# Turning the last row maxima ahead of both halves of the concatenated heads

**Profiler page.** One profiled execution on the slowest core, in us unless ns is written; L12 is line 12 of the kernel. 1 busy time (PEld: TensorE's weight loads), 2 busy tenths in 40 slices (PEclk: granted clock), 3 DMA queues, 4 the chain that ended last, 5 costly groups with the idle time before them and its releaser, 6 DMA issues. The chain is left out here.

```text
span 2826.6 us, 35612 instructions
## 1 busy us (share of the span) xinstructions
PE 2229.2 (79%) x11811; PEld 1427.5 (51%) x11872; DVE 1519.3 (54%) x3206; ACT 937.9 (33%) x1256; POOL 666.6 (24%) x602
## 2 busy tenths in 40 slices
PE   0658888887688882999993578888889823699997
PEld 0224444444476772888883233333333323588886
DVE  7435555554355553555553567777676333455553
ACT  0012222223411110455552024445544611355553
POOL 2111000110133333344442100000000026354443
PEclk9879999999899996999997769999998955799999
DMA  4434442333121111234323623333231051243422
GB/s 135 89 61 76 77 76 57 61 58 54 55 88 41 45 38 50 58 75 105 67 26 90 121 43 62 76 75 67 61 75 24 2 152 31 62 104 68 104 30 26
DMA packets 132634, 188.22 MB, mean 67 GB/s; under 512 B 36846, under 2 KB 82318, under 8 KB 128272
## 3 DMA queue, kind: packets, MB, share of 16 engines
q1 hardware_dynamic: 101776, 156.45, 24.9%
q0 software_dynamic: 30720, 29.99, 7.2%
HBM read 120.50 MB, written 69.60 MB: 67 GB/s over the span
## 5 line engine op out<-in xcount | busy, mean ns | idle before, releaser
L573 DVE TENSOR_REDUCE b_row_max<-banks 128x1 f32<-128x512 f32 x512 | 334.7, 687 | 114.2 <-PE banks L688 100.8
L493 ACT ACTIVATE b_probs<-banks 128x1024 f32<-128x1024 f32 x256 | 254.8, 1026 | 292.8 <-PE banks L724 291.5
L570 DVE TENSOR_REDUCE a_row_max<-banks 128x2 f32<-128x512 f32 (+1 forms) x256 | 147.8, 619 | 201.5 <-PE banks L682 199.7
L493 ACT ACTIVATE a_probs<-banks 128x1024 f32<-128x1024 f32 x128 | 130.5, 1025 | 362.1 <-PE banks L717 362.0
L688 PE MATMUL banks<-b_k_stack,b_q_stack 48*128 48x512 f32 x512 | 222.7, 530 | 27.4 <-DVE b_row_max L573 23.7
L688 PEld LDWEIGHTS banks<-b_k_stack,b_q_stack 48*128 48x128 f32 x512 | 85.9, 197 | 245.3 <-DVE b_row_max L573 219.2
L1304 PE MATMUL banks<-n_rowsT,n_fc_parts 128*128 128x512 f32 x768 | 183.7, 395 | 2.1 <-DVE n_rowsT L1204 2.1
L1304 PE MATMUL banks<-m_rowsT,m_fc_parts 128*128 128x512 f32 x768 | 182.3, 393 | 2.1 <-DVE m_rowsT L1204 2.1
L1224 DVE TENSOR_TENSOR n_hid_parts<-n_hidT,n_hid_parts 128x512 fp32r<-128x512 f32 x128 | 88.7, 693 | 167.0 <-ACT n_hid_parts L1186 167.0
L1319 PE MATMUL banks<-n_hid_parts,n_fc_parts 128*128 128x512 f32 x768 | 178.3, 391 | 0.0
L1319 PE MATMUL banks<-m_hid_parts,m_fc_parts 128*128 128x512 f32 x768 | 178.1, 391 | 0.0
(11 more groups left out here) (234 smaller groups left out, 3845.6 us busy)
## 6 DMA issues: line engine op xcount, KB each, us to landing
qk_parts<-a_parts SPq DMA_DIRECT2D x32, 512.0 KB, 2.8
m_fc<-in_fc SPq DMA_DIRECT2D x16, 1024.0 KB, 7.5
qk_parts<-b_parts SPq DMA_DIRECT2D x32, 512.0 KB, 2.8
n_fc<-in_fc SPq DMA_DIRECT2D x16, 1024.0 KB, 7.3
a_q_stack<-qk_parts SPq DMA_DIRECT2D x96, 128.0 KB, 6.3
a_k_stack<-qk_parts SPq DMA_DIRECT2D x96, 128.0 KB, 9.4
b_q_stack<-qk_parts SPq DMA_DIRECT2D x96, 128.0 KB, 4.4
b_k_stack<-qk_parts SPq DMA_DIRECT2D x96, 128.0 KB, 7.1
```

Of the source, the lines that this page charges most:

```text
L493: act.activation(probs[:, r % 2, s, :], psum[:, 2 + 2 * (n % 2):4 + 2 * (n % 2), :].rearrange("p a c -> p (a c)"), ACT.Exp, scale=SCALE).t ...
L570: ins = dve.tensor_reduce(row_max[:, i, h + odd:h + odd + 3:2], scores, AX.X, ALU.max)
L573: ins = dve.tensor_reduce(row_max[:, i, h:h + 1], psum[:, k % 2, :], AX.X, ALU.max)
```

**Timings so far.**

| | us |
|---|---|
| median of three runs | 2828.58 |
| lowest and highest run | 2822.84, 2831.18 |
| profiled execution, its own time | 2828.36 |
| its span | 2826.6 |
| PE busy | 2229.2 (79%) |
| DVE busy | 1519.3 (54%) |
| ACT busy | 937.9 (33%) |
| POOL busy | 666.6 (24%) |

**Reference program.**

```python
scores = jnp.einsum('bqhd,bkhd->bhqk', q, k) * scale      # 16 heads of 16
scores = jnp.where(mask[None, None], scores, jnp.finfo(scores.dtype).min)  # first attention only
probs = jax.nn.softmax(scores, axis=-1)
out = jnp.einsum('bhqk,bkhd->bqhd', probs, v).reshape(b, s, -1)
return out @ wo
```

**Patch.** In the list of steps, the last turning of the row maxima, N 3, goes ahead of G 0; before, it stood between G 0 and G 1. All three engines follow the new order. Nothing else is changed.

```diff
-    return plan + [("G", 0, 0), ("N", TPS - 1, 1), ("G", 1, 0), ("W", 0, 0), ("W", 1, 0)]
+    return plan + [("N", TPS - 1, 1), ("G", 0, 0), ("G", 1, 0), ("W", 0, 0), ("W", 1, 0)]
```

**After the run.** The kernel needs nearly the same time, 0.49% more.

| | median us | runs |
|---|---|---|
| before | 2829.76 | 11 |
| changed | 2844.78 | 11 |

The ratio changed to before is 1.0049, 95% interval [1.0033, 1.0065]: slower by about 14 us (0.0049 x 2829.76). The profiled execution of the changed kernel has a span of 2841.7 us, 15.1 us above the 2826.6 us before. TensorE's mean granted clock was 0.893 there and 0.901 before.

A forecast was written before the change was run, and what follows sets the result against it. The seam was taken as bound by the maxima's wait for VectorE's negated maxima. Six second-attention seams at 0.65 us paid 4 us, the first attention nothing: +4 us, 2832 us, range 2825 to 2840.

The forecast's parts named there:

- The maxima are not turned sooner: Seam between sequences: the last maxima wait for VectorE's negated maxima (1.11 us idle), so they and the row transfers come no earlier.
- The output product starts later by one half's turning, and six seams of the second attention pay 4 us: Second attention's seams: first half now behind the maxima, output product 0.45 to 1.0 us later; 6 x 0.65 = 4 us.
- The first attention pays nothing, because its scores wait for the row transfers anyway: First attention's seven seams: TensorE waited 1.86 us for row transfers after the output product, more than the delay; no cost.
- The time is 2832 us, for the idle piece is only a rival with a small chance: Whole kernel: 2832 us, 0.83 within 0.3%; 0.13 for slower by over 0.3%, idle piece the strongest way to that.
- the +4 us of the chain alone: Forecast's whole sum: output product later at six second-attention seams, 6 x 0.65 = 4 us, nothing in the first attention.
- the rival: Idle 2.3 us before maxima slows second-attention output products by 1.6 us, 7 x 1.6 = 11 us, about 2844 us; slower: 0.13.

**Why the prediction was wrong.**

**Main cause.** In the changed kernel TensorE's granted clock stands more at the lower of its two levels, 1.2 instead of 2.4 GHz, partly on work that TensorE is bound by; the later output product adds the smaller part. On one chip the runs of the changed kernel took 2849.8 us on average at a mean granted clock of 0.8925, those of the kernel before 2830.7 us at 0.9007. In the 51 runs of the kernel before that the ratios on two chips use, the time falls by about 18 us for each 0.01 of mean granted clock (19 us on one chip, 14 on the other). The difference of 0.0082 is then worth 12 to 16 of the 19 us. That is an estimate from what goes together, and it leaves 3 to 7 us for the longer chain.

What the change does ahead of this is to leave TensorE idle in one piece before the last maxima: 2.1 to 2.3 us, where before it was 0.5 and 0.9 to 1.1 us in the second attention, with the first half's turning between, and 1.5 us in the first. Two runs keep the new order, and with it the late output product, and fill that wait with turnings that feed nothing. With the first half repeated the mean granted clock was 0.901 (before, on that chip: 0.899); with both halves repeated it was 0.906 (changed kernel 0.893, before 0.901), and the kernel took 2825.53 us, the changed one 2849.69 us and the one before 2833.05 us. So idle time at this place costs clock and time. That it accounts for all that the change lost is not shown: the filling also removes low clock that the kernel before had at the same seams, and with one half repeated the time did not clearly come back.

The Trainium skill, "TensorE: Matmul & The Clock Gate", section "HAM oscillation — how this bites in real kernels", describes a kernel whose waits for transfers between bursts of matmuls throttle TensorE again and again. The traces agree in kind: in 8 us behind the maxima at one seam the granted clock was 0.58 in the changed kernel, 0.57 before and 1.00 with the wait filled by both halves.

**"The maxima are not turned sooner": right.** They wait for VectorE's negated maxima. From the start of the last scores of the first pass to the turning of the maxima it took 2.6 us in the first attention in both orders, and 2.8 us in the second attention's even-numbered sequences, also in both.

**"The output product starts later by one half's turning, and six seams of the second attention pay 4 us": right in size.** From the turned maxima to the next scores, summed over the seven seams of the second attention, the two traces with the old order there have 52.5 and 49.5 us, the three with the new order 54.4, 55.9 and 56.2 us: 4.5 us more on average (55.5 - 51.0). This sum holds some clock as well. At full clock the start of the output product moved from 1.40 to 1.96 us behind the maxima. The prediction let the product before run until 1826.55 us at the seam that it read; the row gives 1820.65 + 5.99 = 1826.64 us, which changes nothing in its sum.

**"The first attention pays nothing, because its scores wait for the row transfers anyway": not confirmed.** That slack was sized from one seam with 1.86 us; in the trace before six seams had 0.8 to 3.8 us of it and one had none. In the first trace of the changed kernel three had some and four none, in the second five and two. At the seam that had 1.86 us, with a slow turning of both halves (1.92 us), the output product started 2.74 us behind the maxima instead of 1.39. The sum of the seams is 57.1 to 58.7 us in three traces, against 52.5 and 58.5 us in two with the old order, too wide a spread to tell. With the new order in the first attention alone the kernel took 1.0006 of the time before, interval [0.9977, 1.0034]. Its runs averaged 5.1 us more at a clock lower by 0.0036, worth 6 to 7 us at 18 us for 0.01, so no cost of the chain is seen there; with the new order in the second attention alone it was 8.4 us more at a clock lower by 0.0024, which leaves 4 us.

**"The time is 2832 us, for the idle piece is only a rival with a small chance": the step that failed.** The forecast's sum has no term for the clock: it is the +4 us of the chain alone. By the estimate above the lower clock was worth 12 to 16 of 19 us on one chip. The prediction saw the idle piece of 2.3 us and priced what it might do, but held it unlikely, and put its price in the wrong place. It expected a slower output product at each seam. That product was already slow before (5.3 to 6.8 us in the second attention, 3.72 us at full clock), and it did not get slower: its seven durations add up to 41.6 and 39.3 us in the old order, to 39.7, 39.4 and 40.2 us in the new one. The clock's part of the loss shows in the traces between the seams, in code that is the same. From the first scores to the next turning of the last maxima, over seven sequences of the second attention, the old order took 500.8 and 500.9 us, the new one 505.0, 510.4 and 507.1 us: 6.6 us more on average. In the sequences away from the ends of both attentions a low-clock stretch stood between the seams in 2 of 20 cases with the old order and in 10 of 30 with the new one. Such a stretch makes the same work longer: in the first attention 72.1 to 73.9 us between two seams, where it is 70.5 to 70.8 us without. That the idle piece before the maxima brings these stretches is not shown: with it cut as before they stood in 3 of 10 cases, with it all but filled in 5 of 10, then mostly behind waits of 2.9 to 3.3 us for the row transfers. The time came near the 2844 us that the prediction had given the rival, but not by the way that it had named: that agreement is luck.

**The sum as measured.** In the second attention +4.5 us at the seams and +6.6 us between them; in the first +2.6 us at the seams (58.1 - 55.5) and +1.2 us between (484.2 - 483.0). That is +14.9 us, beside the measured 0.0049 x 2829.76 = 14 us, but each average is of two and three traces with spreads of several us, so the agreement is partly luck.

**A shorter chain does not pay either.** With both halves turned ahead of the maxima the output product started 0.1 to 0.4 us behind them, and the second attention's seams took 40.4 instead of 52.5 us. Yet the kernel took 1.0046 of the time before, [1.0017, 1.0075]. The gain became a wait for the row transfers of up to 5.1 us in the first attention, with a granted clock of 0.66 in 8 us around its end; its stretches between seams grew from 483.6 to 500.0 us. Both the chain and the place of the idle pieces have to be counted.

**What stays open.** How exactly the 14 us split between the longer chain and the clock, and which idle piece brings which low-clock stretch. With the first half turned once more ahead of the maxima, so that the pieces before the maxima are as before and only the chain is longer, the time was 1.0017 of before, interval [0.9989, 1.0046]: about 5 us for the chain by the ratio, 10 us by the medians (2843.04 to 2833.18 us). It took this at a mean granted clock as high as before, 0.901 beside 0.899, so the 18 us for 0.01 do not hold across kernels with repeated turnings. The 24 us of the run with both halves repeated are not the share of the change, as it also removes low clock that the kernel before had. Why the low clock shows between the seams in some sequences and not in others was not tried; in the traces of the old and the new order such a stretch came mostly after a seam with a long one, in those with filled waits also after seams at full clock.

**What to carry to other kernels.**

A small independent piece of TensorE work that runs while TensorE waits is not free to move: before taking it out of a wait, read the idle piece that is left and the granted clock behind it, and look for low clock on all TensorE-bound work that follows, not only on the next instruction. Where a seam shows a clock below 1, filling its waits with work, even repeated work, is worth a trial before any shortening of the chain. Starting something earlier helps only if what it waits for last comes earlier; here the maxima waited for VectorE in either order.

**What the runs showed of the hardware that had not been expected.**

- Idle pieces of 2.1 to 2.3 us next to a few short turnings left the clock at its lower level over much of the output product, and so did pieces of 0.5 and 0.9 to 1.1 us. With the pieces at 0.5 to 0.6 and 0.3 to 0.7 us in the second attention, the output product ran at full clock at all seven seams, 3.72 us each, against 5.1 to 6.8 us in two traces of the changed kernel and 5.3 to 6.8 us in that of the kernel before.
- Repeated turnings that feed nothing made the kernel 24 us faster than the same order without them, and not measurably slower than the kernel before (0.9991, [0.9965, 1.0017]).
- One and the same kernel took about 18 us less for each 0.01 more of mean granted clock, over 51 runs between 2817.29 and 2854.91 us.
- A low-clock stretch can move instead of going away: with both halves turned early, and in the first attention also with both halves repeated, it left the output product and came behind a wait of 2.9 to 5.1 us for the row transfers (granted clock 0.66 and 0.59 in 8 us there), where TensorE-bound work starts.
